# Residual rows written to the output first, and the gated products added to them by GpSimd's DMAs

**Profile.** How to read it: one execution, slowest core, us unless ns; L and a number is a source line. 1 busy time by engine, 2 the same in 40 slices (tenths; PEclk the granted TensorE clock), 3 DMA queues, 4 the chain that set the end, 5 groups by cost and what they waited for, 6 DMA issues and landing times.

```text
span 605.7 us, 8901 instructions
## 1 busy us (share of the span) xinstructions
PE 587.7 (97%) x2868; PEld 457.5 (76%) x2868; DVE 488.0 (81%) x960; ACT 334.0 (55%) x567; POOL 170.2 (28%) x295
## 2 busy tenths in 40 slices
PE   8999999999999999999999999999999899999994
PEld 6887887888888888888888888887676555666542
DVE  6998899898888779788877878867889677886667
ACT  6879486266518526652852675285755244544421
POOL 2244002001000200100010010169954455454436
PEclk9999999999999999999999999999999799999997
DMA  8921000200030030003003000290220000000006
GB/s 342 336 72 38 2 0 1 71 35 2 1 104 0 0 104 0 0 0 104 0 0 104 0 0 0 72 337 21 54 54 1 0 1 1 1 1 1 1 36 242
DMA packets 18011, 32.37 MB, mean 53 GB/s; under 512 B 4054, under 2 KB 4566, under 8 KB 17980
## 3 DMA queue, kind: packets, MB, share of 16 engines
q1 hardware_dynamic: 17980, 32.00, 15.2%
HBM read 24.63 MB, written 7.36 MB: 53 GB/s over the span
## 4 chain that ended last, share of the span: by engine, by line
PE 73%; DVE 12%; POOL 4%; ACT 4%; issue 4%; DMA 2%; SPq 1%; DVEq 0%; POOLq 0%; ACTq 0%
PE ps_a L1862 15%; PE ps_b L1862 15%; PE ps_a L1895 15%; PE ps_b L2143 7%; PE ps_b L1902 3%; PE ps_a L2157 3%; DVE junk_d L1312 2%; PE ps_t L1881 2%; POOL arena L273 2%; PE ps_t L2151 1%; PE ps_b L2103 1%; DMA arena<-in_f_w_t 1%; ACT junk_a L979 1%; PE ps_a L2096 1%; PE ps_a L2089 1%
## 5 line engine op out<-in xcount | busy, mean ns | idle before, releaser
L1312 DVE TENSOR_SCALAR_CACHE_REDUCE junk_d<-k_buf,cand 128x1376 int8<-128x1376 f32 x56 | 91.9, 1640 | 0.3
L979 ACT ACTIVATE junk_a<-k_buf,cand 128x1376 int8<-128x1376 f32 x56 | 80.5, 1437 | 0.7
L1895 PE MATMUL ps_a<-wd_hi,zt_hi 128*128 128x512 f32 (+1 forms) x176 | 72.0, 409 | 0.2 <-DVE zt_lo L1431 0.2
L958 ACT ACTIVATE s_buf<-ps_a 128x1376 f32<-128x1376 f32 x16 | 21.1, 1317 | 92.6 <-PE ps_a L1862 90.3
L1895 PE MATMUL ps_a<-wd_hi,zt_lo 128*128 128x512 f32 (+1 forms) x176 | 69.2, 393 | 0.0
L1895 PE MATMUL ps_a<-wd_lo,zt_hi 128*128 128x512 f32 (+1 forms) x176 | 68.8, 391 | 0.0
L777 POOL TENSOR_TENSOR xres<-xres,gate 128x512 f32<-128x512 f32 x12 | 22.3, 1861 | 131.1 <-DVE gate L1438 131.1
L1862 PE MATMUL ps_a<-wg_hi,xt_hi 128*128 128x512 f32 (+1 forms) x192 | 51.9, 379 | 0.4 <-ACT s_buf L958 0.3
L1862 PE MATMUL ps_b<-wu_hi,xt_hi 128*128 128x512 f32 (+1 forms) x192 | 51.9, 378 | 0.0
L1862 PE MATMUL ps_a<-wg_lo,xt_hi 128*128 128x512 f32 (+1 forms) x192 | 50.7, 373 | 1.1 <-DVE wg_lo L1208 1.1
L1862 PE MATMUL ps_b<-wu_hi,xt_lo 128*128 128x512 f32 (+1 forms) x192 | 50.6, 372 | 0.0
(11 more groups left out here) (267 smaller groups left out, 1335.4 us busy)
## 6 DMA issues: line engine op xcount, KB each, us to landing
xres<-in_x SPq DMA_DIRECT2D x8, 512.0 KB, 3.3
out<-arena SPq DMA_DIRECT2D x16, 256.0 KB, 2.1
xin<-in_x SPq DMA_DIRECT2D x7, 512.0 KB, 3.8
x_scratch<-xres SPq DMA_DIRECT2D x6, 514.0 KB, 4.0
arena<-x_scratch SPq DMA_DIRECT2D x3, 1028.0 KB, 9.5
m_buf<-in_wg_t SPq DMA_DIRECT2D x2, 688.0 KB, 5.1
k_buf<-in_wg_t SPq DMA_DIRECT2D x2, 688.0 KB, 8.0
m_buf<-in_wu_t SPq DMA_DIRECT2D x2, 688.0 KB, 7.6
```

Of the source, the lines that this page charges most:

```text
L958: act.activation(s_buf[:, t, :], ps_a[:].rearrange("p a n -> p (a n)")[:, 0:INNER], ACT.Silu).then_inc(s_ready, 1)
L979: act.activation(junk_a[:], k_buf[:, 1, :], ACT.Sign, bias=c, scale=-1.0, accum_out=below[:, 1:2]).then_inc(act_step, 1)
L1312: dve.tensor_scalar(junk_d[:], k_buf[:, 0, :], c, -float(DROP), ALU.is_lt, ALU.add, accum_out=e).then_inc(cnt_dve, 1)
L1895: last = pe.matmul(ps_a[:, t, :], zs, ws[0:rows, c, :], start=(c == 0 and n == 0), stop=(c == CHUNKS - 1 and n == 2))
```

**Old kernel.**

- median of 3 runs: 608.14 us (608.1 to 608.2)
- profiled execution, its own time: 607.54 us
- its span: 605.7 us
- mean granted TensorE clock: 0.989
- TensorE / VectorE / ScalarE / GpSimd busy: 97% / 81% / 55% / 28% of the span
- HBM read, written: 24.63 MB, 7.36 MB

**Computes.**

```python
x = L0_attn_x                                   # (2, 1024, 512) f32: 2048 tokens
xn = _layernorm(x)
s = _L0_attn_ref(xn, ...)                       # silu(xn wg) sparsified per token, * (xn wu), then wd
g = _silu(_L0_ffn_ref(xn, ...))                 # ternary weights
x = x + s * g                                   # "x1" in the kernel
xn = _layernorm(x)
# block 2: project to 64 dimensions; 4 layers of
#   h = h + conv(silu(layernorm(h))) * scl;  h = h + W2 silu(W1 layernorm(h) + b1) + b2
# then a last layernorm and a projection back to 512
s = _L1_attn_ref(xn, ...)
# one matrix W + sum_e w_e B_e A_e (folded by the kernel), and a bias
g = _silu(_L1_ffn_ref(xn, ...))
return x + s * g
```

**Modification.** In the kernel before, the sum x1 + product is formed in SBUF by VectorE (6 tiles) or GpSimd (10 tiles), and 16 DMAs of SyncE's queue then write the rows. In the changed kernel four DMAs of that queue write the x1 rows of all 16 tiles to the output as soon as the last x1 tile is ready, GpSimd waits for them, and then issues 16 DMAs that each add one tile of products to the rows in DRAM (`accum_op=ALU.add`). The sums on both engines are gone. Ten of the gate product's steps are moved from phases 2 to 8 to behind phase 8, the small product `norm_biases` of phase 1 is cut in two and put at other spots, and the order of ScalarE's last gates is changed to fit.

```diff
-FILLS = ((0, 0, 0, 0, 0, 0, 21), (2, 3, 1, 5, 4, 2, 0)) + ((2, 3, 7, 5, 5, 2, 0),) * 6 + ((1, 3, 6, 3, 0, 6, 0),)
+FILLS = ((0, 0, 0, 0, 0, 0, 21), (2, 3, 7, 1, 2, 2, 0)) + ((2, 3, 7, 5, 4, 2, 0),) * 6 + ((1, 3, 6, 3, 0, 2, 0),)
...
@@ SyncE
-            for m, t in enumerate(ORDERED):
-                done = o_pool if on_pool(m) else o_dve
-                sp.wait_ge(done, summed(m))
-                sp.dma_start(out[t * P:(t + 1) * P, :], x1_row(t)).then_inc(o_out, 16)
+            for loaded in x1_in:
+                sp.wait_ge(loaded, 16)
+            sp.wait_ge(x1_ready, TILES)
+            for g in range(KH):
+                sp.dma_start(out[4 * g * P:4 * (g + 1) * P, :].rearrange("(t q) h -> q t h", q=P),
+                             x1[:, 4 * g:4 * g + 4, 0:HID]).then_inc(o_first, 16)
             sp.wait_ge(o_out, 16 * TILES)
@@ GpSimd
             def last_sum(m):
-                if on_pool(m):
-                    t = ORDERED[m]
-                    pool.wait_ge(o_used, m + 1)
-                    pool.tensor_tensor(x1_row(t), g2[:, slot(t), :], x1_row(t), ALU.add).then_inc(o_pool, 1)
+
+                t = ORDERED[m]
+                pool.wait_ge(o_used, m + 1)
+                pool.dma_start(out[t * P:(t + 1) * P, :], g2[:, slot(t), :], accum_op=ALU.add).then_inc(o_out, 16)
...
             second_root(2 * DEPTH - 1, 1)
-            last_sum(0)
             second_root(2 * DEPTH, 1)
-            last_sum(2)
             pool.wait_ge(ln_w[1], 2 * DEPTH + 1)
-            for m in range(3, TILES):
+            pool.wait_ge(o_first, 16 * KH)
+            for m in range(TILES):
                 last_sum(m)
@@ ScalarE, behind the phases
+            gate_hi(TILES - 1)
+            gate(TILES - 3)
             norm_out(2 * DEPTH, 0, ACT.Identity, par_last[:, 0:1], par_last[:, 1:2])
-            gate(TILES - 2)
...
             squares(2 * DEPTH, 1)
-            gate(TILES - 1)
+            gate(TILES - 2)
...
+            gate(TILES - 1)
@@ VectorE, behind the phases: residual(1), residual(3), residual(m - 1) and residual(15) are gone
@@ TensorE, behind the phases
             for m in range(6, 8):
                 output_bias(m)
                 output(m)
+            gates(4)
             for m in range(8, 11):
                 output_bias(m)
             for m in range(PER_HALF, TILES):
...
                 output(m)
+                if m in (9, 11):
+                    gates(3)
```

More of the change, by code:

```diff
@@ L531, in mixture_kernel @@
         o_used = sem("o_used")
-        o_dve = sem("o_dve")
-        o_pool = sem("o_pool")
+        o_first = sem("o_first")
         o_out = sem("o_out")
@@ L553, in slot @@
             return TAKE_ORDER.index(t)
[L555 to L561, removed]
         STEP_ENDS = [sum(sum(fill) for fill in FILLS[:phase + 1]) for phase in range(len(FILLS))]
@@ L1619, in norm_biases @@
             def norm_biases():
-                dve.wait_ge(bc_ps, 2)
+                dve.wait_ge(bc_ps, 3)
                 dve.wait_ge(last_in, 16 * N_LAST)
@@ L1685, in tables_some @@
                         tables(dve, dve_passed, n // 6, n % 6, n % 6 + 1)
[L1687 to L1691, removed]
             def output(m):
@@ L1769, in _ @@
                         gate_lo(t)
+                    if phase == 1:
+                        tables_some(7, 8)
                     variance(n, d)
@@ L1773, in _ @@
                     if phase == 1:
-                        norm_biases()
-                        tables_some(7, 9)
+                        tables_some(8, 9)
                     widen(q, c)
@@ L1785, in _ @@
                 scan(l, c, True)
+                if phase == 1:
+                    norm_biases()
                 scan(l, c, False)
@@ L1816, in _ @@
             output(1)
-            residual(1)
             fed(DEPTH - 1, 1)
@@ L1821, in _ @@
             variance(2 * DEPTH, 1)
-            residual(3)
             output(4)
@@ L1832, in _ @@
                 output(m)
-                if m > PER_HALF:
-                    residual(m - 1)
-            residual(TILES - 1)
         @block.tensor
@@ L2113, in spread, with norm_biases @@
                 last.then_inc(ln_bc[c], 1)
-            def norm_biases():
+            def norm_biases(layers):
                 pe.wait_ge(last_in, 16 * N_LAST)
-                for l in range(DEPTH):
+                for l in layers:
                     for m in range(2):
@@ L2230, in _ @@
                 variances(n, d)
-                if phase == 1:
-                    norm_biases()
                 gates(fill[2])
                 spread(q, c)
+                if phase == 1:
+                    norm_biases(range(DEPTH // 2))
                 gates(fill[3])
                 spread(n, d)
+                if phase == 1:
+                    norm_biases(range(DEPTH // 2, DEPTH))
                 gates(fill[4])
```

**After the run.** New time over old: 1.0104, so slower.

The changed kernel took 615.47 us (613.82 to 615.58, 4 runs) against 608.12 us (607.77 to 608.20) for the kernel before on the same chip: ratio 1.0104, interval 1.0084 to 1.0124, slower by 7.35 us. The two medians alone have the ratio 1.0121, so the loss is 6.3 us by the ratio and 7.35 us by the medians. The profiled execution took 615.54 us, its span 613.7 us (605.7 us before).

What follows compares the result with a forecast made beforehand. Adding DMAs were to bound the end: 16 tiles at 1.15 us through at 607.5 us, span near 610 us, some 4 us later, taken as 3.4 us; forecast 611.5 us, range 605.0 to 617.5 us.

Steps and rivals of the forecast that it cites:

- DMAs that don't keep up: At the kernel's end, adding DMAs fall behind the products: estimated 1.4 us a tile against 0.69 us plain.
- The rate that was used: For the 16 adding DMAs at the end: 1.15 us a tile, between 1.0 us (reads overlapping) and 1.4 us.
- The start of the flow: No adding DMA starts before VectorE's copy ends, at 590.65 us before the change, some 1.5 us earlier after it.
- The last product at 599.5 us: VectorE's last eight products, without sums between them, take 5.0 us and end at 599.5 us, 3.7 us less.
- Four steps fewer in phase 8: Four of six gate steps between 580.73 and 582.32 us leave, bringing the last layernorm up to 1 us forward.
- One step fewer in each of the phases 2 to 7: One gate step less per phase is worth little, 0.5 us together, for VectorE releases the next product there.
- The early 4.2 MB of residual rows at no cost: Writing the residual rows early falls where the DMA queues are nearly idle and costs nothing.
- The way to the other side: Adding DMAs at 0.8 us a tile or less follow the products closely: gain about 2.5 us, 605.7 us; faster 0.29.

Runs made afterwards that it cites:

- the six later kernels: Six follow-up kernels: five vary the changed kernel's 16 product DMAs, one keeps its moved gate steps with the sums and stores of before; 604.78 to 612.85 and 613.65 us.

**Why the direction was right and the size too small.**

**The main cause.** The changed kernel is slower because its 16 adding DMAs are moved at about 200 GB/s, 1.3 us a tile, where plain stores go at 370 to 380 GB/s, 0.7 us a tile. They are issued from 587.3 us on, the data flows from 588.6 to 611.5 us with one short pause at 591 us, and every engine has been done since 602.5 us. With the adding alone taken out of these DMAs (the output then lacks the residual) the kernel took 607.8 us instead of 615.5 us, 0.9988 of the kernel before instead of 1.0104. Neither GpSimd's issuing nor the packets explain it. GpSimd issued twelve adding DMAs in 10.99 us, 0.92 us each, faster than they moved. Plain stores of SyncE come in packets as small as the adding ones (2,016 for 3.67 MB against 2,304 for 4.20 MB) and went at 375 GB/s. Nor does one adding DMA take long by itself: with tile 15 alone added it landed after 4.5 us, and the kernel took 608.8 us.

The Trainium skill, page "DMA: Bandwidth & Descriptors", section "Rules for kernel authors", says that an accumulating DMA reads its destination and writes it later. The rate of 200 against 380 GB/s, measured here, fits that. But the HBM read of the profile is 24.63 MB with the adding DMAs and without, so the trace does not show the read, and no run here separates it from the addition.

**The bill, in parts of the kernel before.** The moved gate steps and all that went with them made no difference: with them alone the kernel took 608.2 us (0.9991). Taking the sums off VectorE and GpSimd on top, with the products stored plainly by SyncE, gave 604.8 us (0.9930), another 3.7 us less by the ratios. Issuing those stores from GpSimd gave 0.9988, 3.5 us back. Both of these are too large by up to 2 us: two of the four runs with SyncE's stores had a granted clock of 1.0, most runs of the two kernels that it is compared with 0.989 to 0.994. Between the profiled spans of SyncE's and GpSimd's stores lie 1.4 us. The error cancels in the sum. Adding instead of plain stores gave 1.0104, another 7.1 us. Together: -0.5 - 3.7 + 3.5 + 7.1 = +6.4 us by the ratios, where the medians differ by 7.35 us.

**DMAs that don't keep up: right.** The prediction expected that the DMAs would fall behind the products and set the end, and estimated an adding tile at twice a plain one, 1.4 us from 0.69 us. The flow took 22.9 us for 16 tiles, 1.43 us each, and 1.30 us in the steady part. That the whole comes so near 1.4 us is partly luck: the estimate is 0.1 us a tile too high in the steady part, and a slow start, which it did not have, adds some 2 us in all (0.30 MB moved in the first 3 us, where 0.6 MB would move at the steady rate; no run shows why).

**The rate that was used: the step that missed.** The sum did not take that estimate. It went part of the way to 1.0 us a tile, which stood for reads that overlap, and took 1.15 us. So it ended the flow at 607.5 us and the span at 610 us. The flow ended at 611.5 us and the span at 613.7 us. The same sum with 1.4 us a tile would have given 611.5 us, plus 2.5 us of landing. Nothing in the profile of the kernel before spoke for reads that overlap. The forecast then took 3.4 us for a sum that gave 4.3 us (610.0 against 605.7 us), without a reason, and lost another 0.9 us. The predicted 611.5 us was 4 us short of the 615.5 us measured, inside the range of 605.0 to 617.5 us.

**The start of the flow: forecast a little too late, without harm.** It was put near 589.2 us; the first DMA was issued at 587.28 us, and its data flowed from 588.6 us. VectorE's copy ahead of it took 0.43 us where it had taken 1.49 us beside GpSimd's sum, which the prediction had not foreseen.

**The last product at 599.5 us: near, for partly wrong reasons.** It ended at 600.43 us. The prediction let VectorE form eight products back to back. VectorE in fact waited for TensorE three times among them (1.36, 0.65 and 1.12 us), since the ten gate steps now stand between the output tiles. Four steps fewer in phase 8 gave 0.93 us, as forecast (up to 1 us): between the down products (the network's second layer) of phase 7 and of phase 8 lie 13.59 us, 14.52 us before. One step fewer in each of the phases 2 to 7 gave nothing: from phase 3 to phase 7 a phase takes 14.1 us before and after, where 0.5 us had been put for all of them together. Another 1.5 us of the lead was there by phase 2, whose down products began at 495.35 us instead of 496.89 us. Most of that is not the code's doing: the six later kernels, which do the same work on TensorE up to there, began them at 495.35 to 496.83 us. The granted clock dips below 1.0 between 472 and 486 us in all eight profiles, by amounts that differ (0.59 and 0.92 in the two halves of that stretch in the kernel before, 0.94 and 0.81 in the changed one). Whether the steps moved in phase 1 give a part of it, one profile of the kernel before can't show.

**The early 4.2 MB of residual rows at no cost: right.** The kernel that has them and 16 plain stores of SyncE is faster than the kernel before, and TensorE was busy for 9.52 us of the ten from 450 to 460 us with them and for 9.53 us without. No run took them out alone.

**The way to the other side.** The strongest case for a gain was adding DMAs at 0.8 us a tile or less that follow the products closely. They took 1.3 us, and even plain stores from GpSimd only brought the kernel level with the one before.

**What to carry to other kernels.**

Moving a sum into the DMA takes it off the engines and lengthens the transfers of the tail: price it by the rate, here half that of a plain store, for all the tiles that cannot be issued earlier, and compare that with the time in which the engines produce them (here 16 tiles at 1.3 us, 21 us; from the first product at 577.6 us to the last at 600.4 us there were 23 us, of which the DMAs had only the last 13). If an adding DMA is used, it is best issued as soon as its product is there and not behind a wait: with two of the sixteen issued early the kernel took 613.7 us instead of 615.5 us, a gain that is likely but not beyond the noise. And work moved from earlier stages into a tail gives nothing back if the tail waits for the same engine, as VectorE did here for TensorE: with the moved gate steps alone the kernel took 608.2 us, as before.

**What the runs showed of the hardware that was not expected.**

- An adding DMA of 128x512 f32 kept GpSimd for 0.90 us, a plain one 0.54 us, in the execution with tile 15 alone added. In the changed kernel the records of single issues are 0.86 to 2.58 us long and overlap, twelve in 10.99 us. The Trainium skill, page "DMA: Bandwidth & Descriptors", section "Anatomy of one DMA — SWDGE (gpsimd) path", gives about 2.0 us fixed and bytes / 436e3 us on top per DMA; worked out from it, an estimate of 2.6 us for this tile. GpSimd's plain stores here landed after 2.7 us in the median, so the trace agrees for those, but its adding ones took at least 3.9 us, with nothing or little queued ahead of them (4.0 us for the first of the changed kernel, 3.9 us for the first of the kernel with eight added tiles).
- VectorE's 128x512 copy took 1.49 us at 589.16 us in the kernel before, while GpSimd's sum ran from 589.10 to 590.36 us, and 0.43 us in the changed kernel, where GpSimd does nothing at that time. With the moved steps alone and the sums kept it took 1.49 us again, beside a GpSimd sum of 1.26 us. The Trainium skill, page "SBUF — State Buffer", section "Who interferes with whom", says that a copy in a two-port mode and a GpSimd instruction lock each other out. These durations agree with it.
- A dip of TensorE's granted clock in the last phases (0.76 from 570 to 577 us in the profile of GpSimd's plain stores, 1.00 there in the changed kernel) moved the end by about 1.4 us from one execution to another of the same work: between the down products of phases 7 and 8 lay 15.03 us with the dip and 13.59 us without.
